# A fused four-layer block: front and end of the program put in another order

## What was changed

In the front, the copy of the second sequence's transposed x goes from ScalarE to VectorE. The first feed-forward weight's transposes and its copy leave the place ahead of the laying out and become a turn of the ring ahead of the first maxima. The value products of the first sequence are split in two pieces of two tiles and come later, the second sequence's squares come behind the laying out of pair 1, and the order among the first scores, the laying out and the condition columns changes. In the last six steps of attention, the value products of a step are no longer split in halves. At the end, the last unit's quantisation chain on VectorE goes ahead of the residual of tile 3, the layer norm's root is taken over six tiles and then two in place of four and four, the last four operations are interleaved with it, and the second sequence is stored in two pieces.

```diff
+EARLY = NT + 2
-OPENING = [("x", 1, 0), ("x", 1, 1), ("x", 2, 0), ("x", 2, 1), ("max", 0), ("norm",)]
+OPENING = [("x", 1, 0), ("x", 1, 1), ("x", 2, 0), ("x", 2, 1), ("weights", 0), ("max", 0), ("norm",)]
# SyncE: the stores
-            for b in range(B):
-                sp.wait_ge(S[f"ln_y{b}"], NT)
-                sp.dma_start(out_d[b], x4[:, b]).then_inc(stored, 16)
-            sp.wait_ge(stored, 16 * B)
+            sp.wait_ge(S["ln_y0"], NT)
+            sp.dma_start(out_d[0], x4[:, 0]).then_inc(stored, 16)
+            sp.wait_ge(S["ln_y1"], 2)
+            sp.dma_start(out_d[1][:, 0:2, :], x4[:, 1, 0:2]).then_inc(stored, 16)
+            sp.wait_ge(S["ln_y1"], NT)
+            sp.dma_start(out_d[1][:, 2:NT, :], x4[:, 1, 2:NT]).then_inc(stored, 16)
+            sp.wait_ge(stored, 16 * 3)
# TensorE
             def feed_forward_weights(f):
-                if f == 0:
-                    pe.wait_ge(S["x1_done"], NT // 2)
-                    to = bank[0]
-                else:
-                    ring_free(pe, ("weights", f))
-                    to = ring_bank(("weights", f))
+                ring_free(pe, ("weights", f))
+                to = ring_bank(("weights", f))
...
             def lay_out(pair, o):
...
-                    pe.wait_ge(S["ff_evac"], 1)
+                    pe.wait_ge(S["x1_done"], NT)
...
-            feed_forward_weights(0)
             transpose_small(1)
             lay_out(0, 0)
             l0_up(1, 0)
             lay_out(0, 1)
+            lay_out(1, 0)
             l0_up(1, 1)
-            lay_out(1, 0)
...
                     tile(g, c, 1)
-                    values(back // NT, back % NT, 0)
+                    if n < 8 * G:
+                        values(back // NT, back % NT, 0)
...
-                    values(back // NT, back % NT, 1)
+                    values(back // NT, back % NT, 1 if n < 8 * G else None)
...
             scores_for_max(0)
+            lay_out(1, 1)
+            scores_for_max(1)
             condition_columns(1)
-            scores_for_max(1)
-            lay_out(1, 1)
-            value_products(0)
             scores_for_max(2)
             beside_scores(("x", 2, 0))
             scores_for_max(3)
             beside_scores(("x", 2, 1))
             scores_for_max(4)
+            value_products(0, (0, 1))
             scores_for_max(5)
+            beside_scores(("weights", 0))
             beside_scores(("max", 0))
             scores_for_max(6)
             beside_scores(("norm",))
             scores_for_max(7)
+            value_products(0, (2, 3))
# ScalarE
             relu(0)
-            x_out(1)
...
-            def layer_norm_root(b):
-                act.wait_ge(S["mv_done"], NT * (b + 1))
-                act.activation(mv[:, b, :, 1], mv[:, b, :, 1], ACT.Sqrt, bias=eps[:, 1:2]).then_inc(S["ln_root"], 1)
+            def layer_norm_root(n, end):
+                act.wait_ge(S["mv_done"], end)
+                variance = mv[:, :, :, :].rearrange("p b t c -> p (b t) c")[:, n:end, 1]
+                act.activation(variance, variance, ACT.Sqrt, bias=eps[:, 1:2]).then_inc(S["ln_root"], 1)
...
-            weights_out(0)
             small_out(1)
             act.wait_ge(S["first_mm"], 1)
             act.activation(Qst[:, 0, :], bank[2], ACT.Copy).then_inc(S["q_first"], 1)
+            laid_out(1, 0)
+            laid_out(1, 1)
             squares(1, x1, "x1_done")
             root_of_mean(1)
-            laid_out(1, 0)
-            laid_out(1, 1)
             act.activation(warm[:, :], eps[:, :], ACT.Exp)
             laid_out(2, 0)
             laid_out(2, 1)
             normalised(1, x1)
+            weights_out(0)
             max_out(0)
             second_features()
...
-            layer_norm_root(0)
+            layer_norm_root(0, EARLY)
             for t in range(NT):
                 first_scaled(t)
-            layer_norm_root(1)
+            layer_norm_root(EARLY, B * NT)
# VectorE
             first_block(0, range(NT))
+            dve.wait_ge(S["x_tr"], 2)
+            dve.tensor_copy(xT[:, 1, :], bank[5]).then_inc(S["x_evac"], 1)
             x_plus_bias(1)
...
                 row_max(n)
-                if n == 0:
+                if n == 2:
                     conditioned_columns(1)
-                if n == 1:
                     first_root(1)
...
-            def layer_norm():
-                inverse_root(1)
-                dve.wait_ge(S["ln_inv"], 2)
-                dve.wait_ge(S["ln_w1"], NT)
-                dve.wait_ge(S["shift_ready"], 2)
-                for t in range(NT):
-                    dve.scalar_tensor_tensor(x4[:, 1, t, :], xnorm[:, 1, t, :], ln_rstd[:, 1, t:t + 1], shift[:, 1, :],
-                                             ALU.mult, ALU.add).then_inc(S["ln_y1"], 1)
+            def layer_norm(t):
+                dve.wait_ge(S["ln_inv"], 1 if NT + t < EARLY else 2)
...
+                dve.scalar_tensor_tensor(x4[:, 1, t, :], xnorm[:, 1, t, :], ln_rstd[:, 1, t:t + 1], shift[:, 1, :],
+                                         ALU.mult, ALU.add).then_inc(S["ln_y1"], 1)
...
-            for n in range(B * NT):
+            for n in range(B * NT - 1):
...
+            gated_unit(7)
+            largest(7)
+            inverse_scale(7)
+            scale(7)
+            down_residual(3)
             last_quantised_T()
+            statistics(3)
+            mean_and_variance(3)
             down_residual(4)
...
-            inverse_root(0)
+            inverse_root(0, EARLY)
             down_residual(6)
...
             mean_and_variance(7)
+            layer_norm(0)
             mean_taken_off(7)
-            layer_norm()
+            layer_norm(1)
+            inverse_root(EARLY, B * NT)
+            layer_norm(2)
+            layer_norm(3)
```

More of the change, by code:

```diff
@@ L208, in build @@
             x1_done x2_done x3_done cond_ready xb_done cols_ready cols_mm root_done rstd_done   o_rinv x2b_done
-            gates_applied out_scaled q_scaled l0_out down_tr down_T_ready newton newton_pool sq_tok amax_done inv_done scale_done deq_done bn_done mv_done ln_root ln_inv  ln_w0 ln_w1 ln_centred""".split()
+            gates_applied out_scaled q_scaled l0_out down_tr down_T_ready newton newton_pool sq_tok amax_done inv_done scale_done deq_done bn_done mv_done ln_root ln_inv  ln_w0 ln_w1 ln_w_late ln_centred""".split()
         S = {n: sem(n) for n in names}
@@ L627, in feed_forward_weights @@
                     last = pe.transpose(to[:, m * P:(m + 1) * P], src[m], ident[:, :])
-                last.then_inc(S["ring_filled" if f else "ff_tr"], 1)
+                last.then_inc(S["ring_filled"], 1)
             def magnitude():
@@ L668, in queries_or_keys, with value_products @@
                               ).then_inc(S["ring_filled"], 1)
-            def value_products(b):
+            def value_products(b, ts=range(NT)):
                 if b:
@@ L675, in value_products @@
                 to = ring_bank(("values",)) if b else bank[6]
-                for t in range(NT):
+                for t in ts:
                     last = pe.matmul(to[:, t * D:(t + 1) * D], hT[:, b, t * P:(t + 1) * P], qkvoT[:, 2, :],
                                      start=True, stop=True)
-                last.then_inc(S["ring_filled" if b else "v_mm"], 1)
+                if t == NT - 1:
+                    last.then_inc(S["ring_filled" if b else "v_mm"], 1)
             def lay_out(pair, o):
@@ L831, in project @@
                 pe.wait_ge(S["gates_applied"], 2 * B)
-                pe.wait_ge(S["ff_evac"], 2)
+                pe.wait_ge(S["ff_evac"], 1)
                 for t in range(NT):
@@ L1152, in weights_out @@
                 key = "weights", f
[L1153 to L1157, removed]
+                act.wait_ge(S["ring_filled"], TURN[key] + 1)
+                src = ring_bank(key)
                 dst = (gate_hiddenT[:, 0, :], gate_hiddenT[:, 1, :], out_T[:, 1].rearrange("p m d -> p (m d)"),
                        up_T[:, 0, :], up_T[:, 1, :])[f]
-                act.activation(dst, src, ACT.Copy).then_inc(S["ring_done" if f else "ff_evac"], 1)
+                act.activation(dst, src, ACT.Copy).then_inc(S["ring_done"], 1)
             def magnitude_out():
-                act.wait_ge(S["ff_tr"], 2)
+                act.wait_ge(S["ff_tr"], 1)
                 act.activation(absw[:, 1:2], bank[3][:, 0:1], ACT.Copy, scale=1.0 / (D * FF)).then_inc(S["ff_evac"], 1)
@@ L1600, in mean_taken_off, with inverse_root @@
                 dve.scalar_tensor_tensor(xnorm[:, b, t, :], x4[:, b, t, :], mv[:, b, t, 0:1], w_sq[:, :],
[L1601 to L1605, removed]
-            def layer_norm():
-                inverse_root(1)
-                dve.wait_ge(S["ln_inv"], 2)
-                dve.wait_ge(S["ln_w1"], NT)
-                dve.wait_ge(S["shift_ready"], 2)
-                for t in range(NT):
-                    dve.scalar_tensor_tensor(x4[:, 1, t, :], xnorm[:, 1, t, :], ln_rstd[:, 1, t:t + 1], shift[:, 1, :],
```

(17 more changed lines are left out.)

## The program it belongs to

```python
# L0: adapter whose weights depend on cond
Wd_b = Wd + ((cond @ Wdd.T + bdd) * 0.1).reshape(B, 128, 128)      # Wu_b likewise
x = x + relu(x @ Wd_b.T + bd) @ Wu_b.T + bu
# L1: 16-head attention and a SwiGLU, each behind a conditioned RMS norm
x = x + alpha_a * attention(gamma_a * rmsnorm(x) + beta_a, W_q, W_k, W_v, W_o)
h = gamma_f * rmsnorm(x) + beta_f
x = x + alpha_f * ((silu(h @ gate_w.T) * (h @ hidden_w.T)) @ out_w.T + out_b)
# L2: gated feed forward with quantised rows and quantised down weights
h = x * (cond @ norm_w.T + 1) * rsqrt(mean(x * x) + 1e-6)
val, gate = split(h @ up_w.T)
x = act_quant(val * gelu(gate)) @ weight_quant(down_w).T + x
# L3: layer norm with a conditioned shift
x = ((x - mean) * rsqrt(var + 1e-5) * w + b + tanh(cond @ lin_w.T + lin_b)) * w + b
```

## Where the time went without the edit

| | before |
|---|---|
| time, median of 3 | 201.97 us |
| profiled execution: its time / its span | 202.0 us / 200.1 us |
| granted TensorE clock, mean | 0.986 |
| TensorE busy | 178.2 us, 89% |
| VectorE busy | 147.9 us, 74% |
| ScalarE busy | 135.4 us, 68% |
| GpSimd busy | 56.9 us, 28% |
| chain that ended last | TensorE 63%, VectorE 21%, ScalarE 6%, DMA 4% |

### One profiled run, no edit

How to read it: one execution, slowest core, us unless ns; L and a number is a source line. 1 busy time by engine, 2 the same in 40 slices (tenths; PEclk the granted TensorE clock), 3 DMA queues, 4 the chain that set the end, 5 groups by cost and what they waited for, 6 DMA issues and landing times.

```text
span 200.1 us, 3896 instructions
## 1 busy us (share of the span) xinstructions
PE 178.2 (89%) x1321; PEld 89.6 (45%) x1321; DVE 147.9 (74%) x273; ACT 135.4 (68%) x302; POOL 56.9 (28%) x153
## 2 busy tenths in 40 slices
PE   0699889989999998998989899899999999999940
PEld 0344756544433243543434334364446665744520
DVE  2668535897676999787897999659947733399994
ACT  2030477889778677887878978858763466769891
POOL 8997100076310111111103111105400223011663
PEclk9999999999999999999999999999999999999995
DMA  4999605993998000000000000000000000000002
GB/s 145 355 391 331 225 11 181 272 223 108 291 247 193 16 3 5 0 5 3 2 5 0 2 5 3 2 7 0 3 0 2 0 0 3 0 0 0 2 3 106
DMA packets 7822, 15.76 MB, mean 79 GB/s; under 512 B 1210, under 2 KB 3194, under 8 KB 7546
## 3 DMA queue, kind: packets, MB, share of 16 engines
q1 hardware_dynamic: 7546, 15.37, 25.6%
q0 software_dynamic: 256, 0.13, 0.2%
HBM read 10.68 MB, written 4.72 MB: 77 GB/s over the span
## 4 chain that ended last, share of the span: by engine, by line
PE 63%; DVE 21%; ACT 6%; DMA 4%; issue 4%; SPq 1%; POOL 0%; DVEq 0%; POOLq 0%; ACTq 0%
PE bank L767 12%; DVE maxes L1496 10%; PE bank L737 10%; PE bank L997 7%; PE bank L847 6%; PE bank L725 6%; DMA hyper<-in_L_cond_Wdd 4%; PE bank L544 3%; PE bank L971 3%; DVE hyper L1501 2%; PE bank L748 2%; PE bank L818 2%; PE bank L649 2%; ACT spare L1127 1%; PE bank L627 1%
## 5 line engine op out<-in xcount | busy, mean ns | idle before, releaser
L1496 DVE TENSOR_REDUCE maxes<-bank 128x2 f32<-128x1024 f32 x64 | 77.1, 1223 | 13.3 <-PE bank L725 13.1
L1274 ACT ACTIVATE probs<-bank 128x512 f32<-128x512 f32 x128 | 68.7, 599 | 15.4 <-PE bank L737 12.2
L737 PE MATMUL bank<-Qst,Kst 64*128 64x512 f32 x128 | 43.6, 463 | 0.0
L767 PE MATMUL bank<-probs,Vst 128*32 128x256 f32 (+1 forms) x448 | 39.2, 421 | 3.0 <-DVE hyper L1501 2.9
L725 PE MATMUL bank<-Kst,Qst 64*128 64x512 f32 x128 | 39.9, 453 | 1.0 <-DVE maxes L1496 1.0
L737 PEld LDWEIGHTS bank<-Qst,Kst 64*128 64x128 f32 x128 | 18.7, 184 | 22.7 <-ACT probs L1274 14.4
L414 POOL CAST max_split<-maxes 128x8 fp32r<-128x8 f32 x16 | 3.0, 189 | 61.0 <-DVE maxes L1496 61.0
L725 PEld LDWEIGHTS bank<-Kst,Qst 64*128 64x128 f32 x128 | 15.9, 184 | 6.9 <-DVE maxes L1496 5.2
L767 PEld LDWEIGHTS bank<-probs,Vst 128*32 128x32 f32 x448 | 9.0, 107 | 20.5 <-ACT probs L1274 13.3
L422 POOL COPY Vst<-spare 128x36 f32<-128x36 f32 x32 | 6.6, 219 | 31.8 <-PE bank L767 31.8
L997 PE MATMUL bank<-up_T,hT 128*128 128x512 f32 x32 | 14.9, 599 | 0.0
(11 more groups left out here) (203 smaller groups left out, 273.0 us busy)
## 6 DMA issues: line engine op xcount, KB each, us to landing
hyper<-in_L_cond_Wdd SPq DMA_DIRECT2D x4, 512.0 KB, 6.1
hyper<-in_L_cond_Wdu SPq DMA_DIRECT2D x4, 512.0 KB, 8.5
kept_rows<-Qst SPq DMA_DIRECT2D x8, 256.0 KB, 3.7
kept_rows<-hyper SPq DMA_DIRECT2D x8, 256.0 KB, 3.2
Qst<-kept_rows SPq DMA_DIRECT2D x2, 512.0 KB, 8.8
Kst<-kept_rows SPq DMA_DIRECT2D x2, 512.0 KB, 9.5
Qst<-kept_rows SPq DMA_DIRECT2D x2, 320.0 KB, 5.3
Kst<-kept_rows SPq DMA_DIRECT2D x2, 320.0 KB, 6.9
```

Source lines behind the costliest of these rows:

```text
L737: pe.matmul(ring_bank(key), Kst[at:at + SEP, pair, c * P:(c + 1) * P], Qst[at:at + SEP, pair, :], start=True, stop=True).then_inc(S["ring_ ...
L767: mm = pe.matmul(OT_BANK[VW * j:VW * (j + 1), at:end], Vst[:, c, j, :], probs[:, c % 2, j, at:end], start=c == 0 and half != 1, stop=c == ...
L1274: act.activation(probs[:, c % 2, j, :], ring_bank(("e", g, c, j)), ACT.Exp, scale=ATTN_SCALE).then_inc(S["ring_done"], 1)
L1496: dve.tensor_reduce(maxes[:, pair % 2, :, t], S_BUF[n % 2][:, :].rearrange("p (q k) -> p q k", k=L), AX_X, ALU.max).then_inc(S["s_maxed"], 1)
```

## Timing with the edit

The edit hardly moved the run time (+0.44%).

The changed kernel takes 202.60 us (median of 13 runs, 202.11 to 203.07), the kernel before 201.82 us (13 runs): ratio 1.0044, 95% interval 1.0033 to 1.0056. It is slower by 0.4%, and the 200.5 us of the forecast lies outside all its runs.

What follows compares the result with a forecast made beforehand. ScalarE and TensorE's order of work were taken to bound the front, with TensorE nearly always busy from about 48 us. Savings of 1.0 + 0.2 + 0.3 = 1.5 us of 201.97 gave 200.5 us, range 199.6 to 201.6.

Steps and rivals of the forecast that it cites:

- Front: From the start to attention's exponentials: earlier starts, of which only 1.0 us was counted at the exponentials.
- the first laying out of the heads: In the front: without the wait behind the first weight's copy it begins near 30.8 us, 1.2 us earlier in all.
- the third row maximum: In the front: value products leave the gap ahead of it, so it may come 1.6 us earlier than 38.11 us.
- The first normalised transpose: In the front: at 27.26 us before, expected only 0.5 us earlier, as VectorE has the copy before its root.
- the copy of a feed-forward weight: In the front: ScalarE gets this 0.59 us back ahead of the first exponential, so only 1.0 us counts there.
- Middle: Last six steps of attention: undivided value products save overhead, counted as 0.2 us.
- End: After VectorE's last operation: the last store carries half the bytes, 0.3 us counted of 2.5 us to the span's end.
- The root of the layer norm taken earlier: At the end on VectorE: same work in another order, with next to no idle time before, buys under 0.1 us.
- The named way to a slower time: Ring weight and later tile 3 delay hand-ons by 0.6 and 0.4 us, front's gain drains: 202.5 us; slower 0.06.

## Afterwards

### Why the prediction was wrong

The forecast was 1.5 us faster; the kernel is 0.8 us slower. The main cause is the middle: in the last six steps of attention the value products (probabilities times values) of a step stand whole behind the fourth score tile, not half behind the second and half behind the fourth. With only that put back the kernel took 200.58 us in place of 202.60; with only that changed in the old kernel it took 203.64 in place of 201.84.

- **Front: 1.0 us forecast, 0.9 us measured.** With the front's lines alone the kernel took 200.81 us against 201.73. The first exponential came 1.03 us earlier (44.24 to 43.21), and 1.28 us when it is counted from the last VectorE operation ahead of the changed instructions, where this trace was already 0.25 us late. Of the steps, the first laying out of the heads began at 30.55 us (forecast 30.8), and the third row maximum, behind 33.80 us and two of 1.2 us each, came about 2 us earlier (forecast 1.6). The first normalised transpose was forecast to begin 0.5 us earlier and began only 0.14 us earlier (27.26 to 27.12), or 0.39 us counted in the same way. Counting the gain at the exponentials and not at the maxima gave the right size, but not for the reason given, that ScalarE gets the copy of a feed-forward weight (0.59 us) back there. In the changed kernel the chain of the work that ended last reaches the first exponential through TensorE, over that weight's transposes (0.58 us) and a piece of the first sequence's value products (0.64 us), and ScalarE waited 0.33 us for its tile. That the time came so close to 1.0 us is partly luck: in the trace with the front alone, VectorE's end lost 0.4 us again.
- **Middle: the step that failed.** It read "undivided last value products save overhead in six steps; I count 0.2 us". The sign was wrong, and the loss was 1.8 to 2.0 us. The step counted instructions and did not ask what stood next to them. Score tiles reach ScalarE through a ring of three banks. With four tiles in a row the fourth needs the first one's bank, and TensorE waits 0.24 to 0.45 us for ScalarE's exponential; over six steps 2.31 us, where the kernel before had no idle time ahead of a score tile. Each of the first five steps became 0.42 or 0.43 us longer; the sixth gave 0.22 us back, since TensorE had waited there 0.33 us for VectorE before the change. After the wait, 1.0 us of value products and the step's other work run with nothing new for ScalarE, which waited 14.5 us for tiles in place of 12.2. No run separates this second effect from the wait for the bank, and none changed the number of banks.
- **It is the place, and not the undivided product.** With the products divided again but both halves behind the fourth tile, the kernel took 202.51 us and showed the same waits. With the product whole behind the second tile it took 199.99 us, 1.7 us under the kernel before, with no idle time ahead of a tile. The overhead that the forecast meant to save does exist: whole products took 1.00 us, two separated halves 0.57 us each, 0.14 us more in a step and about 0.8 us in six. Of the two places tried for a whole product, only the one behind the second tile saved anything.
- **End: 0.3 us forecast, 0.2 us measured**, within the noise of the two times (200.81 us with the new front alone, 200.58 us with the new front and the new end). The store of the second sequence in two pieces gave its 0.3 us in the traces (2.4 to 2.1 us from VectorE's last operation to the end). The root of the layer norm taken earlier, which the prediction put under 0.1 us and did not add to its sum, gave nothing: with the old and the new order, VectorE ended at 196.77 and 196.78 us. Against the kernel before, VectorE's end even took 0.3 us longer (8.10 in place of 7.78 us from TensorE's third-last transposes of quantised rows to VectorE's last operation), so between these two traces the end as a whole gave nothing.
- **The named way to a slower time**, 202.5 us, was the weight in the ring and the later tile 3 of the end, 0.6 and 0.4 us, with the front's gain draining into waits for the maxima. The gain did not drain: it was still 1.0 us at the last scores for the maxima (126.43 to 125.45 us). The weight's 0.58 us did lie on the chain, and the end's longer 0.3 us on VectorE may be tile 3's, which no run tried by itself; but neither makes the kernel slower, as with front and end changed and the middle as before it took 200.58 us. That 202.5 us lies near the measured 202.60 is chance: the slower time came by a way that was not named.

With the middle's cost taken from the old kernel, where it was changed alone, the parts can be checked against the whole: 0.9 us from the front, 0.2 us from the end and -1.8 us from the middle give -0.7 us, against 0.8 us slower.

### What to carry to other kernels

In this kernel, one engine feeds another through a ring of three buffers, and work that does not use the ring gives the consumer time: parting the ring items with the long piece of it, so that no four of them stood in a row, and keeping the long piece away from the step's other such work took 2.6 us off (202.60 to 199.99). Elsewhere the same count is worth making. Before merging or moving an instruction of the busiest engine, write down the cyclic order of the step, and count items in a row and the longest stretch without one; here that decides 2 us, and the instructions saved decide 0.14 us a step. When several changes are made at once, take the total at a few landmarks of the trace (one ahead of the change, first exponential, last maximum, last value product): it shows at once in which stretch a gain was lost, and how late the trace was before the change could act.

### What the runs showed of the hardware

How a sequence of value products is divided did not matter where it ran without a break: eight instructions of 512 columns and sixteen of 256 both took 1.07 us. A separate group cost 0.07 us more than its half share (0.57 against 0.50 us).

At the end, VectorE and GpSimd may act on each other. Two kernels ran the same code there, and one gave back about 0.4 us of its lead. In the kernel before, the last residual on VectorE began 0.02 us ahead of GpSimd's additions of the shift:

```profile
194.57 0.29 DVE L1589 BATCH_NORM_STATS2 bn<-x 128x6 f32<-128x128 f32 x1
194.78 0.34 DVE L1583 SCALAR_TENSOR_TENSOR x<-bank,deq,xb 128x128 f32<-128x128 f32 x1
194.80 1.80 POOL L493 TENSOR_TENSOR x<-xnorm,shift 128x128 f32<-128x128 f32 x4 [0.64 <-ACT xnorm L1148]
...
195.37 0.45 DVE L1600 SCALAR_TENSOR_TENSOR xnorm<-x,mv,w_sq 128x128 f32<-128x128 f32 x1
```

With the front alone changed, it began 0.22 us behind them, and the operation of two SBUF inputs behind it took 0.61 in place of 0.45 us:

```profile
193.54 1.74 POOL L493 TENSOR_TENSOR x<-xnorm,shift 128x128 f32<-128x128 f32 x4 [0.64 <-ACT xnorm L1145]
193.76 0.35 DVE L1578 SCALAR_TENSOR_TENSOR x<-bank,deq,xb 128x128 f32<-128x128 f32 x1 [0.15 <-issue]
...
194.35 0.61 DVE L1595 SCALAR_TENSOR_TENSOR xnorm<-x,mv,w_sq 128x128 f32<-128x128 f32 x1
```

At the last transposes of quantised rows, TensorE of this kernel was 1.27 us ahead (192.86 to 191.59 us), and at VectorE's last operation the lead was 0.85 us (197.62 to 196.77). "SBUF — State Buffer" of the Trainium skill, section "Who interferes with whom", says that a VectorE instruction with two SBUF inputs contends with a GpSimd instruction that reads SBUF. The stretched operation agrees with it in part: in both kernels the next one of the same form ran inside the same additions and took 0.35 us, as it did elsewhere. The late residual has one tensor in PSUM and one in SBUF. GpSimd's additions began 1.26 us earlier as well, so that without a delay the residual would again have begun within 0.02 us of them. What delayed it stays open: no run here moved GpSimd's work away, so the cause of the 0.4 us was not shown.
